# Where TensorE waits for the second weights and the first activated rows of an expert

## What was changed

Before, TensorE's stream has three waits at the head of layer 2: all eight high pieces of the second weights, all eight low pieces, and the activated rows of layer 1's first eight steps. After, these stand behind the matmuls of layer 1's steps 12, 14 and 11. The wait for the other activated rows stays ahead of layer 2's step 4. No arithmetic and no other engine's stream changes.

```diff
@@ -1202,11 +1202,14 @@
                     if has_next and 0 <= k - LISTS_AT < HOTS:
                         for t in range(NT // HOTS):
                             list_tokens((k - LISTS_AT) * (NT // HOTS) + t)
+                    if k == 11:
+                        tally.next(hid_ready, MT)
+                    if k == 12:
+                        tally.next(w2hi_ready, PIECES)
+                    if k == 14:
+                        tally.next(w2lo_ready, PIECES)
                 for n in range(ST):
-                    if n == 0:
-                        tally.next(w2hi_ready, PIECES)
-                        tally.next(w2lo_ready, PIECES)
-                    if n % TPC == 0:
+                    if n == TPC:
                         tally.next(hid_ready, MT)
                     tally.wait(y_taken, tally.add(y_taken) - 2)
                     for m in range(MT):
```

## The program it belongs to

```python
G, idx = jax.lax.top_k(scores.T, k)          # k = 1024, eight experts
X_in = xt[idx]                               # 1024 x 256 for each expert
h = jax.nn.gelu(jnp.einsum('ekd,edh->ekh', X_in, W1) + b1[:, None, :], approximate=False)
X_e = jnp.einsum('ekh,ehd->ekd', h, W2) + b2[:, None, :]     # h: 1024 x 1024
contrib = (G[..., None] * X_e).reshape(E * k, D)
out = jnp.zeros((N, D), dtype=x.dtype).at[idx.reshape(-1)].add(contrib)
```

## Baseline

| what | us |
|---|---|
| time, median of 3 (792.14 to 792.47) | 792.38 |
| the profiled execution's own time | 791.92 |
| its span in the profile | 790.1 |
| TensorE busy with matmuls | 700.4 (89%) |
| VectorE busy | 578.4 (73%) |
| ScalarE busy | 374.8 (47%) |
| layer 1's matmuls (line 1198, 768 of them), busy | 187.2 |
| layer 2's matmuls (line 1214, 1536 of them), busy | 192.9 |

### Profiler output for the unedited kernel

The page is one execution under the profiler, slowest core; times in us unless marked ns, Lnnn a source line. Parts: engine busy times, 40 slices in busy tenths (PEclk is TensorE's granted clock), DMA queues, the critical chain, the costliest instruction groups (busy, mean ns, idle before and its releaser), DMA issues.

```text
span 790.1 us, 13863 instructions
## 1 busy us (share of the span) xinstructions
PE 700.4 (89%) x4466; PEld 502.2 (64%) x4466; DVE 578.4 (73%) x1282; ACT 374.8 (47%) x723; POOL 402.2 (51%) x435
## 2 busy tenths in 40 slices
PE   4689999899989989520698999999999999999996
PEld 3344445445544533320478889798897988979896
DVE  4856887878887876568597694976949769497662
ACT  3267587677757667454152351523515235152430
POOL 1045585657656576121517628276382763827415
PEclk9589999999999999755799999999999999999999
DMA  8562464458343560410104525245252452524303
GB/s 220 131 152 81 109 173 116 120 132 217 85 116 80 157 213 1 134 60 0 54 1 120 100 81 75 66 119 100 80 74 66 119 100 80 74 65 120 47 9 45
DMA packets 58693, 76.88 MB, mean 97 GB/s; under 512 B 7168, under 2 KB 46080, under 8 KB 58624
## 3 DMA queue, kind: packets, MB, share of 16 engines
q1 hardware_dynamic: 46368, 59.64, 27.7%
q0 software_dynamic: 12288, 16.79, 12.7%
HBM read 38.12 MB, written 16.78 MB: 69 GB/s over the span
## 4 chain that ended last, share of the span: by engine, by line
PE 75%; DVE 13%; issue 5%; POOL 3%; ACT 2%; DMA 1%; SPq 0%; DVEq 0%; POOLq 0%; ACTq 0%
PE bank L1214 23%; PE bank L1198 23%; PE bank L951 5%; PE bank L970 5%; PE bank L984 3%; PE bank L988 3%; PE bank L935 3%; PE bank L993 2%; DVE copies L1495 2%; PE bank L922 2%; DVE maxes L1321 2%; PE bank L1177 2%; PE bank L1008 1%; POOL res L1724 1%; DVE kst L1287 1%
## 5 line engine op out<-in xcount | busy, mean ns | idle before, releaser
L1214 PE MATMUL bank<-w2s,hid 128*128 128x256 f32 x1536 | 192.9, 285 | 6.5 <-issue 6.5
L1214 PEld LDWEIGHTS bank<-w2s,hid 128*128 128x128 f32 x1536 | 186.5, 192 | 9.6 <-issue 9.5
L1198 PE MATMUL bank<-xt,w1s 128*128 128x512 f32 x768 | 187.2, 398 | 1.7 <-DVE xt L1633 1.7
L1715 POOL TENSOR_TENSOR sq<-ex 128x512 f32<-128x512 f32 x128 | 138.7, 1100 | 89.6 <-ACT ex L700 89.2
L1198 PEld LDWEIGHTS bank<-xt,w1s 128*128 128x128 f32 x768 | 141.7, 188 | 32.7 <-issue 1.9
L868 ACT ACTIVATE hact<-bank,b1c 128x512 f32<-128x512 f32 x128 | 88.2, 689 | 112.0 <-DVE hid L1649 57.7
L1321 DVE TENSOR_REDUCE maxes<-bank 128x3 f32<-128x462 f32 (+1 forms) x192 | 102.1, 581 | 26.1 <-PE bank L951 25.5
L1793 POOL TENSOR_TENSOR carrier<-carrier 128x1 f32<-128x1 f32 x72 | 36.5, 507 | 158.4 <-DVE tok_next L1610 118.3
L1813 POOL DMA_INDIRECT out_dram<-y,tok_now x64 | 100.0, 1562 | 13.8 <-issue 11.2
L1649 DVE TENSOR_TENSOR hid<-hact,hid 128x512 fp32r<-128x512 f32 x128 | 94.4, 738 | 1.2
L700 ACT ACTIVATE ex<-bank 128x512 f32<-128x512 f32 x128 | 72.6, 592 | 29.2 <-PE bank L970 28.8
(11 more groups left out here) (167 smaller groups left out, 886.2 us busy)
## 6 DMA issues: line engine op xcount, KB each, us to landing
qs<-qhi SPq DMA_DIRECT2D x64, 128.0 KB, 2.5
w1raw<-w_dram SPq DMA_DIRECT2D x8, 1024.0 KB, 8.0
w2raw<-w_dram SPq DMA_DIRECT2D x8, 1024.0 KB, 5.5
ks<-kst SPq DMA_DIRECT2D x96, 48.0 KB, 1.9
xc<-x_dram SPq DMA_DIRECT2D x8, 512.0 KB, 3.9
qs<-qlo SPq DMA_DIRECT2D x32, 128.0 KB, 2.5
xr<-x_dram SPq DMA_DIRECT2D x8, 512.0 KB, 5.5
out_dram<-x SPq DMA_DIRECT2D x8, 512.0 KB, 5.6
```

Of the source, the lines that this page charges most:

```text
L1198: last = pe.matmul(HIDB[k % 4][:, :], w1s[a][:, at:at + P], xt[b][:, d, h * CT:(h + 1) * CT], start=(i == 0 and d == 0), stop=(i == 2 and ...
L1214: last = pe.matmul(YB[n % 2][:, 0:D], hid[a][:, m, n * P:(n + 1) * P], w2s[b][:, m * D:(m + 1) * D], start=(m == 0 and i == 0), stop=(m == ...
L1715: pool.tensor_tensor(sq[:, (quad % 2) * 4 + 2 * i + part, :], e, e, ALU.mult)\
```

## On the chip

The kernel now needs 0.97% more time.

The changed kernel took 801.44 us (median of 6, 799.92 to 804.25) against 792.62 us for the kernel before in the same comparison (median of 6, 792.14 to 794.86). The ratio is 1.0097, with a 95% interval of 1.0073 to 1.0120: slower by about 1%. The profiled execution took 801.41 us and its span is 799.6 us, 9.5 us more than before.

The account below looks back on a forecast made before the run. The prediction took TensorE to be held by VectorE's late last low piece of the second weights. Seven experts losing 1.4 us each add 9.8 us, giving 802.2 us, range 800.2 to 803.8.

Parts of the forecast that it names:

- The idle time at layer 2's head is VectorE's lateness, not the sequencer's work on four waits: Layer 2's head, middle expert: TensorE's 0.73 us idle ends with VectorE's last low piece at 565.46 us; 6.5 us per run.
- VectorE's pace stays as it was: Layer 1: VectorE depends on TensorE only at the start, so its last low piece still comes at 565.46 us.
- One step, 1.4 us, is lost in each of seven experts: Ahead of step 15: TensorE waits until about 565.65 us, then runs it; layer 2 starts one step later, about 567.1 us.
- The stop for the activated rows, behind step 11, is absorbed: Behind layer 1's step 11: row ready at 559.82 us, TensorE there near 559.2 us; the longer wait that follows absorbs it.
- The last expert loses nothing, and all later waits have slack: Last expert: no gap at layer 2's head, sixteen steps take 22.3 us, so no loss; all later waits have slack.
- The sum: Whole kernel: seven experts times 1.4 us, or 9.8 us more, giving 802.2 us.
- The rival, in which the waits at the head are only overhead and about 787 us are left: Layer 2's head: sequencer only works through waits, weights already there; most of 6.5 us goes, about 787 us; faster 0.05.

## Review

### Why the prediction was right, and where a step was not

The main cause of the measured slowdown: TensorE's wait for the low halves of the second weights now stands ahead of layer 1's last step (step 15, six matmuls), and VectorE makes the last of these halves so late that the wait blocks there. That step, which used to run inside this wait, now runs after it, and layer 2 starts one step later, 1.45 us in a middle expert. With this wait alone moved the kernel took 806.75 us against 793.99 us, a ratio of 1.0155; with the other two alone moved the ratio was 0.9981 (0.9962 to 0.9999). In a middle expert at the full clock, moving the one wait costs the same as moving all three: 50.66 and 50.65 us against 49.32 us before.

- **The idle time at layer 2's head is VectorE's lateness, not the sequencer's work on four waits.** Right. The profile put the 0.73 us down to "issue", which means that it saw no cause, but the last low piece ended at 565.46 us and layer 2 started at 565.65 us. With the pieces made earlier and the waits left at the head, that gap went. Perfetto Trace Analysis in the Trainium skill, section Optimization Strategy, asks which instruction updates the semaphore that a gap waits for. By that reading the trace agrees: the end of the piece lies 0.19 us ahead of the first matmul.
- **VectorE's pace stays as it was.** Right: the last piece came 24.27 us after the expert's first matmul before and after the change.
- **One step, 1.4 us, is lost in each of seven experts.** Right in the six middle ones up to the size: layer 2 started 1.45 us later (25.91 against 24.46 us), and 1.31 us per expert remained. Layer 2 itself took 0.12 us less (24.74 us from 571.38 to 596.12, against 24.86 us), and most of this lies in its first 96 matmuls, 11.51 us against 11.60 us; it no longer starts from a standstill, and step 15 does, with 1.51 us to layer 2's start where a step in a row takes 1.39 us.
- **The stop for the activated rows, behind step 11, is absorbed.** Right in the middle experts: with this wait and the one for the high halves moved alone, layer 2 started after 24.44 us against 24.46 us. This step failed in the first expert. There TensorE stood for 2.26 us, the granted clock came back at 0.51, and the four steps after it took 7.25 us up to layer 2 instead of 5.6 us. By the time step 14 was done the low pieces were there (the last ended at 417.78 us; ScalarE took step 14's bank at 418.51 us), so the wait ahead of step 15 cost nothing. At the full clock step 14 would have been done by about 416.6 us (an estimate, 412.46 us and three steps of 1.39 us), and the predicted wait would have blocked until 417.78 us. The first expert took 1.98 us more: 1.68 us between its step 2 and layer 2, lost at another wait than the prediction said; 0.41 us ahead of step 2, where transposes waited for a DMA and none of the moved waits stands; and 0.11 us less in layer 2.
- **The last expert loses nothing, and all later waits have slack.** Right: the last expert's layer 1 took 22.29 us in both traces, and layer 2's matmuls, all experts together, had 0.0 us of idle time ahead of them after the change.
- **The sum.** Seven times 1.4 us is 9.8 us. The two traces show six times 1.31 us, and 1.98 us in the first expert: 9.83 us. The spans differ by 9.5 us, as the first expert begins 0.3 us sooner with the change. That the two sums agree so closely is luck: in the first expert another loss, with 0.41 us that are not the change's, made up for what the six others fell short of 1.4 us. The timed ratio, 1.0097 (1.0073 to 1.0120), is 7.7 us (5.8 to 9.5) on 792.62 us, and the medians differ by 8.8 us; the forecast 9.8 us were a little too many.
- **The rival, in which the waits at the head are only overhead and about 787 us are left.** It fell twice. The gap was a real wait, and with the gap gone the time stayed at a ratio of 1.0010 (0.9982 to 1.0038), because TensorE then stood 0.92 us at layer 2's step 2 for a PSUM bank (where matmuls leave their results) that VectorE had not yet emptied.

The strongest rival for the cause was the activated rows' wait, which has nearly as much idle time in the trace after (6.0 us against 7.0 us; 8.7 us where the weight loads' own rows are counted). It fell in the middle experts. Further, the loss follows the piece and not the place of the waits: with the three waits left as changed and the pieces made in another order, the last piece came 1.35 us sooner, layer 2 started 1.37 us sooner, and the kernel was back at a ratio of 1.0005 (0.9985 to 1.0025).

### What to carry to other kernels

A wait that really blocks belongs directly ahead of the first instruction that needs its data; put earlier, it turns work that ran inside the wait into work that runs after it, and costs that work's whole time (here one step of 1.4 us per expert). Before moving a wait, look up when its last release comes in the producer's timeline and what the waiting engine could do until then; idle time for which the profile names no cause ("issue") may still be a wait. And idle time in a list of waits is no price list: 0.65 us of new idle time in a middle expert cost nothing, because a later wait swallowed it. Taking a wait away is not always time gained either: with the 0.73 us ahead of layer 2 gone, TensorE stood 0.92 us at the next wait.

### What the hardware showed that was not expected

Stops of about 2 us had different sequels. In the kernel with the low pieces' wait alone moved, stops of 2.08, 2.08 and 2.07 us in middle experts were followed by a step 15 of 1.66 us, while others of 1.85, 2.08 and 2.06 us were followed by one of 2.72, 2.64 and 2.92 us; the granted clock in these steps was 1.00 in the first three and 0.55, 0.57 and 0.50 in the others. In the first expert of the kernel before, a stop of 2.23 us left the clock at 1.00; in the first expert of the changed one a stop of 2.26 us left it at 0.51, and in the two other kernels with the activated rows' wait moved, stops of 2.26 and 2.11 us there were followed by 0.52 and 0.60 over the next 2.9 us. None of the six stops of 1.16 to 1.19 us in the changed kernel was followed by a slow step. TensorE: Matmul & The Clock Gate in the Trainium skill, section What's actually happening, names two levels, 1.2 and 2.4 GHz, set by how busy TensorE has been; the granted clocks here agree, with 0.50 and 1.00 at the ends. What decides between stops that are alike is not shown here. In these traces it made one long stop dearer than two short ones: with one wait moved, and a stop of about 2 us in a middle expert (3.58 us in the first), the ratio was 1.0155; with all three moved, and stops of 0.65 and 1.18 us, it was 1.0097.
